# Local attention layers: inputs shifted by transfers, the product with the inverse lengths on GpSimd, a new order of the frame

### Which function is being tuned?

```python
DIM, DEPTH, HEADS, DIM_HEAD, WINDOW = 128, 2, 8, 64, 64
def shift_token(t):                      # second half of the channels, one token later
    t1, t2 = jnp.split(t, 2, axis=-1)
    t2 = jnp.pad(t2, ((0, 0), (1, 0), (0, 0)))[:, :-1]
    return jnp.concatenate([t1, t2], axis=-1)
def l2norm(t):
    return t / jnp.clip(jnp.linalg.norm(t, axis=-1, keepdims=True), 1e-12)
def _layer(x, wqkv, qs, ksc, wo, lg, lb, w1, b1, w2, b2):
    q, k, v = jnp.split(shift_token(x) @ wqkv, 3, axis=-1)     # then to heads
    q, k = l2norm(q) * qs, l2norm(k) * ksc
    q, k = rotary_xpos(q, k)   # q*cos*scale + rotate_half(q)*sin*scale; k with /scale
    x = x + local_attention(q, k, v) @ wo                      # windows of 64, look back one
    h = layernorm(shift_token(x)) * lg + lb
    a, g = jnp.split(h @ w1 + b1, 2, axis=-1)
    return x + (a * gelu(g)) @ w2 + b2
# outside: x = x + layernorm(local(layernorm(x)))
```

### What was edited?

The input's two shifted copies, made by VectorE, become two transfers of SyncE's queue. The maximum with 1e-24 and the product of the rotated rows with the inverse lengths move from VectorE to GpSimd (`resize_behind`, after the probabilities' product of the same slot). In the frame, each `t` comes last or second, and an `m` or `v` first. The tail's norms are spread over later slots of VectorE and GpSimd and the tail's transposes move from point (0, A) to (4, A).

```diff
-    frame_slots = (("t2", "m2", "v0"), ("t3", "v1", "m3"), ("t0", "m0"), ("t1", "m1"))
+    frame_slots = (("m2", "v0", "t2"), ("v1", "t3", "m3"), ("m0", "t0"), ("m1", "t1"))
...
-    late_at |= {(0, "A"): "tail", (3, "B"): "back"}
+    late_at |= {(3, "B"): "back", (4, "A"): "tail"}
...
+            def shift(s):     # SyncE
+                if s >= 2:
+                    sp.wait_ge(a_up, a_number(s - 3, "v1") + 1)
+                if s >= SEQS:
+                    sp.wait_ge(c0_down, number("out", s // 2 - PAIRS + pairs_back["out"]) + 1)
+                source = core.normed_t[:, seq_at(s)]
+                sp.dma_start(shifted[0:HALF, s % 2, :], source[0:HALF]).then_inc(shifted_in[s % 2], 16)
+                sp.dma_start(shifted[HALF:C, s % 2, 1:SEQ], source[HALF:C, 0:SEQ - 1]).then_inc(shifted_in[s % 2], 16)
...
-                    pe.wait_ge(shifted_ready, of + 1)
+                    pe.wait_ge(shifted_in[at], 32 * (of // 2 + 1))
...
             # GpSimd, in scale(s, j, m):
+                pool.tensor_scalar(part, part, 1e-24, None, ALU.max)
+                pool.drain()
                 pool.tensor_tensor(part, part, half_powers[:], ALU.pow).then_inc(scaled, 1)
+            def resize(s, j, m):
+                t, part = divmod(m, 2)
+                by_head = raw[:, 2 * j + t, part, :].rearrange("p (h d) -> p h d", d=HD)
+                pool.wait_ge(turned, s * 4 + m + 1)
+                pool.wait_ge(scaled, s * 4 + m + 1)
+                pool.tensor_tensor(by_head, by_head, size[:, j, t, part, :].unsqueeze(2).broadcast_to(
+                    [P, HEADS, HD]), ALU.mult).then_inc(rotated, 1)
+            def resize_behind(s, j, h):
+                if h == 0 and live(s + 1):
+                    resize(s + 1, 1 - j, 3)
+                elif h > 0 and live(s + 2):
+                    resize(s + 2, j, h - 1)
...
             # GpSimd, in slot(i, u, has_next), last line:
+                resize_behind(2 * i + j, j, h)
...
             # VectorE, in sum_squares and rotate:
-                dve.drain()
-                dve.tensor_scalar(part, part, 1e-24, None, ALU.max).then_inc(sized, 1)
...
-                dve.tensor_tensor(rows, rows, turned_part[:, m % 2, :], ALU.add)
-                dve.drain()
-                dve.wait_ge(scaled, s * 4 + m + 1)
-                dve.tensor_tensor(by_head, by_head, size[:, j, t, part, :].unsqueeze(2).broadcast_to(
-                    [P, HEADS, HD]), ALU.mult).then_inc(rotated, 1)
+                dve.tensor_tensor(rows, rows, turned_part[:, m % 2, :], ALU.add).then_inc(turned, 1)
...
-                if h == 1 and live(s + 3):
-                    if live(s + 1):
-                        dve.wait_ge(a_up, a_number(s, "v1") + 1)
-                    shift(s + 3, 1 - j)
```

More of the change, by code:

```diff
@@ L2516, in local_layers @@
     bank1_items = ("a1", "wo1", "rows", "turn_z", "g1", "wo0", "a0")
-    bank0_items = ("a2", "out") + (("back",)) + ("g0", "g2")
+    bank0_items = ("a2", "out", "back", "g0", "g2")
     STEADY = max(pairs_back.values())
@@ L2539, in local_layers, with turned_before @@
                (5, "B"): "g0", (6, "A"): "g1", (6, "B"): "g2", (6, "C"): "wo0", (7, "B"): "a0"}
-    late_at |= {(0, "A"): "tail", (3, "B"): "back"}
+    late_at |= {(3, "B"): "back", (4, "A"): "tail"}
+    def turned_before(kind, step):
+        first_of_step = kind in ("a2", "out", "back")
+        return max(0, min(step - 2 - PAIRS - int(first_of_step), PAIRS))
     with ExitStack() as ctx:
@@ L2569, in local_layers @@
         c0_up, c0_down, c1_up, c1_down = sem("c0_up"), sem("c0_down"), sem("c1_up"), sem("c1_down")
-        shifted_ready, squared, sized = sem("shifted_ready"), sem("squared"), sem("sized")
-        scaled, part_ready, rotated = sem("scaled"), sem("part_ready"), sem("rotated")
+        cleared, shifted_in = sem("cleared"), [sem("shifted_in_0"), sem("shifted_in_1")]
+        squared, sized = sem("squared"), sem("sized")
+        scaled, part_ready, turned, rotated = sem("scaled"), sem("part_ready"), sem("turned"), sem("rotated")
         x1_ready, late_shifted_ready, bent_ready = sem("x1_ready"), sem("late_shifted_ready"), sem("bent_ready")
@@ L2626, in _ @@
             sp.dma_start(masks[:], dram["window"]).then_inc(weights_in, 16)
+            def shift(s):
[6 more added lines that the diff above has]
+                sp.dma_start(shifted[HALF:C, s % 2, 1:SEQ], source[HALF:C, 0:SEQ - 1]).then_inc(shifted_in[s % 2], 16)
+            sp.wait_ge(cleared, 1)
+            shift(0)
+            shift(1)
             for s in range(2 * STEPS):
+                if live(s + 2):
+                    shift(s + 2)
                 for t, low in enumerate((slice(64, P), slice(0, 64))):
@@ L2712, in late @@
                 if kind == "tail":
-                    pe.wait_ge(c0_down, taken_before(bank0_items, step))
+                    pe.wait_ge(c0_down, taken_before(bank0_items, step) + len(items_at(("a2", "out", "back"), step)))
                     tail.pe(pe, step - 3 - PAIRS)
@@ L2718, in late @@
                 bank, up, down = bank_of(kind)
-                if kind == "a2":
-                    wait_from(pe, tail.turned_stored, min(step - 2 - PAIRS, PAIRS))
+                if kind in bank0_items:
+                    wait_from(pe, tail.turned_stored, turned_before(kind, step))
                 wait_from(pe, down, n)
@@ L2953, in powers @@
                     norm.power(pool, step - 1)
-                if u == 5 and occurs("back", step):
+                if u == 2 and occurs("tail", step):
+                    tail.of_x.power(pool, step - 3 - PAIRS)
+                if u == 6 and occurs("back", step):
                     tail.of_branch.power(pool, step - 2 - PAIRS)
-                if u == 7 and occurs("back", step):
-                    tail.of_x.power(pool, step - 2 - PAIRS)
             def slot(i, u, has_next):
@@ L2972, in _ @@
                         scale(s + 2, s % 2, h)
+                    resize_behind(s, s % 2, h)
             normalise(0, 0)
@@ L2978, in _ @@
         def _(dve):
-            dve.memset(shifted[:], 0.0)
+            dve.memset(shifted[:], 0.0).then_inc(cleared, 1)
             dve.memset(late_shifted[:], 0.0)
@@ L2988, in _ @@
             dve.sem_inc(tables_ready, 1)
[L2990 to L2993, removed]
-                dve.drain()
-                dve.sem_inc(shifted_ready, 1)
             def sum_squares(s, j, m):
@@ L2999, in sum_squares @@
                 part = size[:, j, m // 2, m % 2, :]
-                dve.tensor_reduce(part, squares[:, m % 2, :].rearrange("p (h d) -> p h d", d=HD), AX.X, ALU.add)
-                dve.drain()
-                dve.tensor_scalar(part, part, 1e-24, None, ALU.max).then_inc(sized, 1)
+                dve.tensor_reduce(part, squares[:, m % 2, :].rearrange("p (h d) -> p h d", d=HD), AX.X,
+                                  ALU.add).then_inc(sized, 1)
             def rotate(s, j, m):
@@ L3088, in late @@
                     pair = step - 2 - PAIRS
-                    if u == 4:
+                    if u == 5:
                         dve.wait_ge(c0_down, number("back", step) + 1)
                         tail.dve_branch(dve, pair)
-                    elif u == 5:
+                    elif u == 6:
                         tail.of_branch.apply(dve, pair, lambda r: core.branch[:, r, :], lambda r: core.branch[:, r, :])
                         dve.drain()
+                    elif u == 7:
                         x = core.x[:, pair * PT:(pair + 1) * PT, :]
@@ L3097, in late @@
                         dve.drain()
-                    elif u == 6:
+                if occurs("tail", step):
+                    pair = step - 3 - PAIRS
+                    if u == 1:
                         tail.of_x.find_moments(dve, lambda r: core.x[:, pair * PT + r, :])
-                    elif u == 7:
+                    elif u == 2:
                         tail.dve_fresh(dve, pair)
```

### Where does the old version spend its time?

How to read it: one execution, slowest core, us unless ns; L and a number is a source line. 1 busy time by engine, 2 the same in 40 slices (tenths; PEclk the granted TensorE clock), 3 DMA queues, 4 the chain that set the end, 5 groups by cost and what they waited for, 6 DMA issues and landing times. The chain is left out here.

```text
span 3809.5 us, 57777 instructions
## 1 busy us (share of the span) xinstructions
PE 2900.8 (76%) x17280; PEld 1922.7 (50%) x17281; DVE 2247.1 (59%) x5886; ACT 1922.4 (50%) x4554; POOL 1415.7 (37%) x1323
## 2 busy tenths in 40 slices
PE   4548995569854868899988869998658368496798
PEld 1116773347842535555555535555458334354576
DVE  7857883541235677777787745667412458785344
ACT  4436652424634157777877737777236346110232
POOL 0002220115232267666766614444253533364000
PEclk8769996879976679999999979999779779697799
DMA  3440002124831010000000004433458212000000
GB/s 63 76 80 1 11 6 78 44 87 130 243 92 39 1 54 12 12 9 12 12 10 10 12 16 137 120 116 117 128 165 229 83 58 84 2 0 0 24 0 22
DMA packets 193605, 228.35 MB, mean 60 GB/s; under 512 B 25457, under 2 KB 156259, under 8 KB 192995
## 3 DMA queue, kind: packets, MB, share of 16 engines
q1 hardware_dynamic: 178658, 202.51, 19.1%
q0 software_dynamic: 8192, 16.79, 1.4%
q10 hardware_dynamic: 6528, 6.29, 1.2%
HBM read 165.26 MB, written 40.36 MB: 54 GB/s over the span
## 5 line engine op out<-in xcount | busy, mean ns | idle before, releaser
L2936 POOL TENSOR_TENSOR local_size<-local_size,local_half_powers 128x8 f32<-128x8 f32 x128 | 256.9, 2007 | 196.5 <-DVE local_size L3002 192.8
L1067 DVE TENSOR_TENSOR moe_outs<-bank,moe_record 128x128 f32<-128x128 f32 x160 | 46.2, 291 | 311.3 <-PE bank L763 307.7
L843 ACT ACTIVATE moe_hid<-bank,moe_record 128x128 f32<-128x128 f32 x640 | 182.4, 369 | 83.5 <-PE bank L750 82.9
L1581 POOL TENSOR_TENSOR ssm_decay<-ssm_decay,ssm_future 128x1024 f32<-128x1024 f32 x64 | 136.7, 2137 | 213.9 <-DMA ssm_decay<-ssm_sums_of 213.9
L2648 PE MATMUL bank<-local_wqkv,local_shifted 128*128 128x512 f32 x384 | 196.8, 619 | 24.2 <-DVEq L2994 19.9
L4024 POOL TENSOR_TENSOR rwkv_added<-rwkv_values_of,rwkv_rows_of 128x256 f32<-128x256 f32 x128 | 80.1, 626 | 286.6 <-PE bank L3999 204.1
L2829 ACT ACTIVATE local_probs<-bank,local_peak 128x128 f32<-128x128 f32 x512 | 183.5, 395 | 4.3 <-issue 2.6
L883 POOL DMA_INDIRECT moe_found<-moe_sorted_outs,moe_slots x128 | 122.7, 959 | 161.4 <-DMA moe_sorted_outs<-moe_outs 92.0
L875 POOL DMA_INDIRECT moe_sorted_rows<-normed,moe_slots x128 | 123.2, 963 | 154.6 <-DMA moe_sorted_rows<-normed,moe_slots 81.1
L763 PE MATMUL bank<-moe_seconds,moe_hid 128*128 x1280 | 177.0, 283 | 3.7 <-ACT moe_hid L843 1.9
L119 POOL TENSOR_TENSOR branch_norm_shifted<-branch_norm_moments,eps 128x4 f32<-128x4 f32 x48 | 9.6, 199 | 454.4 <-DVE branch_norm_moments L112 454.3
(11 more groups left out here) (586 smaller groups left out, 8316.6 us busy)
## 6 DMA issues: line engine op xcount, KB each, us to landing
moe_record<-in_moe_records_dram SPq DMA_DIRECT2D x160, 322.0 KB, 3.6
ssm_decay<-ssm_sums_of SPq DMA_DIRECT2D x64, 768.0 KB, 4.8
mamba_decay<-mamba_sums_of SPq DMA_DIRECT2D x16, 768.0 KB, 4.9
moe_sorted_rows<-moe_found SPq DMA_DIRECT2D x20, 512.0 KB, 6.5
moe_rows_in<-moe_sorted_rows SPq DMA_DIRECT2D x80, 128.0 KB, 3.6
moe_sorted_outs<-moe_outs SPq DMA_DIRECT2D x80, 128.0 KB, 3.5
local_across<-local_values SPq DMA_DIRECT2D x64, 128.0 KB, 2.2
rwkv_kept<-rwkv_keep SPq DMA_DIRECT2D x8, 768.0 KB, 15.2
```

The costliest lines, as they stand in the source:

```text
L843: last = act.activation(hid[:, k % 2, f, :], hbank[k % 2][:, f * UNIT:(f + 1) * UNIT], ACT.Gelu_apprx_tanh, bias=record[:, k, B1 + f:B1 + ...
L1581: pool.tensor_tensor(diagonal, diagonal, future[:].unsqueeze(1).unsqueeze(1).broadcast_to([P, QUAD, 2, P]), ALU.add).then_inc(masked, 1)
L2936: pool.tensor_tensor(part, part, half_powers[:], ALU.pow).then_inc(scaled, 1)
```

### What were the times without the change?

| what | value |
|---|---|
| median of 3 runs | 3807.47 us (3800.7 to 3810.6) |
| the profiled execution's own time | 3811.32 us |
| its span, first to last instruction | 3809.5 us |
| mean granted TensorE clock | 0.867 |
| PE busy over the span | 2900.8 us (76%) |
| DVE busy | 2247.1 us (59%) |
| ACT busy | 1922.4 us (50%) |
| POOL busy | 1415.7 us (37%) |
| attention units of the local layers | from 1386.8 to 2205 us |

### Faster or slower?

Change in run time: +0.81%.

The changed kernel took 3831.56 us (median of 10 runs, 3825.47 to 3849.35) against 3801.14 us (3792.16 to 3812.72) for the kernel before on the same chips: a ratio of 1.0081, with a 95% interval of 1.0062 to 1.0099. That is 30 us slower. The profiled execution took 3833.73 us, its span is 3831.9 us, its mean granted TensorE clock 0.864.

The account below looks back on a forecast made before the run. The prediction took TensorE, about 88% busy in the attention units, as the limit, with GpSimd becoming as full. 48 us for steps plus 8 for the start minus 15 for VectorE's relief made 41 us slower: 3848 us, 3795 to 3900 in 8 of 10.

Parts of the forecast that it names:

- GpSimd's unit, forecast at 6.0 us: GpSimd's list per attention unit: 4.6 us without waits, plus product about 1.1 and maximum with drain 0.34, makes 6.0 us.
- 3 us per step for GpSimd being as full as TensorE: Sixteen attention steps of 51.3 us: GpSimd as full as TensorE, short units not caught up; 3 us each, 48 us.
- The start, forecast at 8 us: At the start, where GpSimd already runs back to back and gets 1.25 us more per product: 8 us slower.
- Relief of VectorE, forecast at 15 us: VectorE loses a 699 ns product and 432 ns maximum per unit and 32 input copies, little waited for: 15 us gained.
- the two tail norms: Second layer's attention steps: counted as GpSimd load, bringing its work per step to 52.3 us from 49.6; no gain claimed.
- The forecast of 41 us: Whole kernel: 48 us for the steps plus 8 for the start minus 15 for VectorE's relief, 41 us slower.
- The way to the other side (3790 us): Attention units: reordering hides every new wait, TensorE regains waits for rows and norms; 3790 us; faster by over 0.3%: 0.17.

### Why the prediction came near, and where a step of it failed

**The cause.** The change is slower because it gives GpSimd both the product with the inverse lengths and the maximum, and its list then needs 5.9 to 6.3 us per attention unit, about the 6.4 us that a unit takes in the steady steps of the kernel before. With the product alone taken back to VectorE the kernel took 3767.05 us instead of 3831.56, with the maximum alone taken back 3790.87, with both taken back 3782.14. TensorE waited 41.5 us for GpSimd in the steady stretch of the changed kernel, 2.4 us in the kernel before, where it waited another 16.6 for the same rows on VectorE. The granted clock is a smaller part at most: in the two traces it stood at the lower level for 71 us of the attention units after and 45 before, worth up to 13 us, an estimate (half of the difference, if TensorE was busy all that time). Its falls can themselves come of the waits; that wasn't separated.

**GpSimd's unit, forecast at 6.0 us.** Right, with a spread that was not forecast: 5.93 us in one unit and 6.27 in the next. The product cost 1.04 us and its gap, as taken from the probabilities' product. The maximum with its drain was forecast at 0.34 us; it took 0.24 us without the drain in the short cases, and 0.61 to 0.69 us when VectorE was at work on two inputs in SBUF.

**3 us per step for GpSimd being as full as TensorE.** The forecast took all sixteen steps as 51.3 us. That is near their mean (818 us by 16 is 51.1), but in the kernel before they ran from 38.5 to 57.9, and the cost is as uneven. In the steady steps of layer one 51.3 us became 54.4, which looks like the 3 us, but part of it is the new order of the frame: with both operations back on VectorE and the order kept, the eight steps from the third on took 426.7 us, against 440.1 in the changed kernel and 413.0 in the kernel before. So the two operations cost 1.7 us per step there, 2.6 in the five steps with the tail's work, and 7.5 in each of the first two, in which little of the earlier pairs' late work has begun and TensorE has less to do. Taken together, the forecast for the two operations on GpSimd was 48 for the steps, 8 for the start and 15 back for VectorE's relief, 41 us; with both operations back on VectorE, and nothing else of the change undone, the kernel took 3782.14 us, so they cost 49.

**The start, forecast at 8 us.** From VectorE's clearing of the shifted inputs to the first probabilities' product it was 53.3 us before (1337.61 to 1390.89) and 57.9 after (1332.37 to 1390.24): 4.6 us longer. The transfers hide part of the cost: with both operations back on VectorE and the transfers kept it was 49.5 us, so the two operations cost 8.4 us here, near the 8. Each of these is one profiled execution.

**Relief of VectorE, forecast at 15 us.** No run shows this term by itself. With the product on VectorE, moving the maximum alone to GpSimd gave 15 us (3782.14 to 3767.05), but that is the same number by chance: it is net of the maximum's cost on GpSimd, and it goes with a wait of TensorE for ScalarE's copies (29.3 us, then 5.2) that the new order had made. With the old order and neither operation on GpSimd the kernel took 3765.53 us. Of the transfers nothing is measured beyond noise on the whole. Of the 186 us of work that left VectorE (products 89.5, maxima 55.2, copies 41.6), 60 came back as longer operations on the rotated rows.

**The step that failed: the spread tail has no term in the sum.** The prediction counted the two tail norms as load on GpSimd and looked for nothing where they had stood. Put alone on the kernel before, the spread tail and the later transposes took 3770.58 us, ratio 0.9921 (0.9897 to 0.9946), 30 us faster, and the steps with the tail's work fell from between 56.1 and 57.9 us to between 50.8 and 53.4. The sign of this was in the trace of before: its steps with the tail's work took 57 us against 51.3 for the others with the same attention, and TensorE's granted clock in the second stretch was 0.95 against 0.99. Which of its moved norms or transposes brings how much wasn't tried.

**A second term left out: the order of the frame.** With the product and the maximum on VectorE, the new order took 3782.14 us and the old 3765.53, as TensorE then stands 29.3 us for ScalarE's copies ahead of its transposes. The kernel with the old order also has the transfers and the spread tail, and the spread tail alone had 3770.58, so order and transfers together cost about 12. The way from the kernel before to the changed one is thus -30 for the tail, 12 for order and transfers, 49 for the two operations. That these make about the 30 us measured is arithmetic, as each kernel is the next one's base, and no check on them; in another sequence the shares would differ, since the two operations don't simply add. The forecast of 41 us came near partly by luck: what it counted came out 8 too small, and what it left out, 30 one way and 12 the other, partly cancels.

**The way to the other side (3790 us).** Its condition was that GpSimd's new waits hide. They don't hide with both operations there. With one of them the kernel was under the kernel before (3767.05 and 3790.87 us), but both times with the spread tail, which gives 30 us by itself; against neither operation on GpSimd the maximum alone gave 15 us and the product alone cost 9.

**A rival that fell in part.** That GpSimd's power ahead of the probabilities delays the turn, and the list would fit in another order: with the two swapped the kernel took 3827.93 us, and TensorE's 26.8 us of waiting for the probabilities and 14.7 for the rows became 40.8 us for the rows. But GpSimd's busy time fell by 61 us with the swap, to what it is with the maximum alone taken back (3790.87 us), and the time hardly followed. So both the length of the list and its order count, and how they share the 49 us stays open.

### What carries over to other kernels?

Before giving work to an engine that looks a third idle, add up its list for one round of the loop, gaps included, and set it against the round's time on the engine that is the limit, in the lightest round as well as the mean: here the rounds were 6.4 us in the steady steps and 4.8 in the lightest. The list of 4.6 us left room for the maximum (5.1 us, 3767 us in all), hardly for the product (5.8 us, 3791 us against 3782 without it), and not for both (5.9 to 6.3 us, 3832 us). A sum of busy times isn't all of it: a list as full as that with the product, in an order in which a long wait stands early, took 3828 us. The worth of a move depends on what else was moved: the same maximum on GpSimd gave 15 us with the product on VectorE and cost 41 with it on GpSimd. A change of several parts has to be priced part by part, the side parts too: the spread tail's 30 us was the largest gain in it and stood beside the headline.

### What did the runs show of the hardware?

GpSimd and VectorE slow each other when both work in SBUF. Of the 128 maxima on GpSimd in the changed kernel, 80 took over 0.4 us, and every one of them overlapped one of VectorE's two-input operations on the rotated rows; of the 48 short ones (about 0.24 us) 42 overlapped none. In the other direction, 92 of VectorE's 256 two-input operations there took over 0.8 us, against 3 of 384 in the kernel before, 62 us in excess of 0.69 us each; at the median they ended 0.55 us behind the GpSimd operation that ran when they started. Where only the maximum was on GpSimd and the product on VectorE, it was the same (904 ns mean for the addition); with both on VectorE it was not (692 ns mean). The maximum on VectorE, with one input, was stretched too: in the kernel before it took about 0.17 us in 93 of 128 cases, and more in 35, up to 1.24 us, all of which overlapped an operation of GpSimd. One case from the changed kernel, GpSimd in order of time:

```profile
1747.80 1.07 POOL L2982 TENSOR_TENSOR local_probs<-local_probs,local_total 128x512 f32<-128x512 f32 x1
1748.84 1.49 POOL L2969 TENSOR_TENSOR local_raw<-local_raw,local_size 128x512 f32<-128x512 f32 x1
```

and VectorE in order of time:

```profile
1748.05 1.37 DVE L3048 TENSOR_TENSOR local_raw<-local_raw,local_turned_part 128x512 f32<-128x512 f32 x1
```

VectorE's addition is recorded from 1748.05, behind the start of GpSimd's probabilities' product; it takes 1.37 us instead of 0.69 and ends 0.55 us after that product. GpSimd's next product, recorded from 1748.84, meets this addition and takes 1.49 us instead of 1.04.

The Trainium skill's page "SBUF — State Buffer", section "Who interferes with whom", states that a VectorE instruction with two SBUF inputs contends with a GpSimd instruction that reads SBUF, that the port pair the two share is an exclusive lock, and that issue order decides who blocks. The trace agrees in the case above: the addition ends 0.55 us behind the first product, and the second product, which met the addition, is 0.45 us longer.

The granted clock fell behind a wait of TensorE in the changed kernel and not always in the kernel before. Behind the 1.99 us in which TensorE waited for ScalarE's shifted rows, the 5.3 us from 1733.9 us had a mean granted clock of 0.68 of full speed, between its two levels of 1.2 and 2.4 GHz, and the scores took 1.97 us instead of 1.09:

```profile
1733.90:1739.20 5.30, 5.30 (x42) 4.00 (x39) 2.92 (x7) 2.10 (x9) 1.86 (x3) 0.68 0.01 3
```

Before the change TensorE waited 2.43 us at the same place, up to 1703.55 us, and the scores behind it took 1.09 us; a step later, behind the same wait up to 1754.87 us, they took 1.34. What makes the difference is open; no run here isolates it. With the product back on VectorE the clock of both stretches was 0.99, so part of the 64 us may be the clock's: up to 25 us, an estimate (half of the difference between the 71 and the 20 us that the two traces show at the lower level). How much it is was not separated.
